# Layer-3 edge stage of a graph network: collecting, adding and rescaling moved one step further behind the weighing, with a third buffer of weighed rows

## The chip, the cores and the metric

The kernel runs on one core of a Trainium2 chip. The metric is the device time of one execution in microseconds (us). The kernel before was timed three times: 1791.8, 1793.45 and 1800.47 us, median 1793.45 us. One more execution was profiled.

## What is computed

Four graph layers over 3125 nodes with 256 features, joined by residual connections. The graph has 53125 edges, sorted by destination. The part around the change is the last layer, a GATv2 attention layer with 4 heads of 64 features:

```
x_l = x @ W_l.T ; x_r = x @ W_r.T
s = leaky_relu(x_l[src] + x_r[dst] + edge_attr @ W_e.T)      # per edge, 4 x 64
alpha = einsum(s, att)                                       # per edge and head
amax = segment_max(alpha, dst) ; ex = exp(alpha - amax[dst])
denom = segment_sum(ex, dst)
out = segment_sum(ex/denom * x_l[src], dst)
```

Each node also has an edge to itself whose attributes are the mean of its edges' attributes.

## The kernel before, in words

The edges lie in tiles of 128. A tile of edges that touches two tiles of destination nodes is worked on once for each, which gives 440 **items** (ITEMS); each item belongs to one of 25 node tiles. The stage that the change touches (lines 1822 to 2361) runs over the items in three units: a **pair** (2 items, one *step* `s`), a **quad** (4 items, `q`, one every two steps, 110 in all) and a **group** (20 items, `g`, one every ten steps, 22 in all). Every engine has its own loop over the steps 0 to LAST_STEP (239); each loop names, with `quads_at(s, lag)` and `groups_at(s, lag)`, what it does for which quad or group in that step. So the order of the work on each engine is written out by hand, and a "step" is the same number on all engines, though the engines need not be in it at the same time.

What is done, with the step in which it stands:

- POOL gathers the rows `x_l[src]` of an item by an indirect DMA into one of 44 slots of `arena` (L1954). A slot may be written again when the quad that lay in it has been weighed by DVE and by ACT.
- SP loads places, edge attributes, one-hot matrices (`load_onehots`, L1979, quad q at step 2q+13, waiting until quad q-4 has been collected) and masks.
- PE, `sums(s)`: sums of the pair in PSUM banks 0 to 3, matmuls L2027, L2030 and, except in every fourth step, L2033. In the steps with s % 4 == 3 DVE adds the gathered rows instead (`fill`, L2211).
- ACT, `bend(s)` (L2126, L2127): copies the sums into `soft`. DVE, `scale_soft(q)` (step 2q+2, L2202) and `reduce_soft(q)` (step 2q+3, L2222): the logits of the quad.
- Once per group: DVE `mask`, `scans`, `states` (10g+14), `top(g)` (10g+16, lines 2262 to 2282), `deposit(g)` (10g+18); PE `turn`, `spread_ends`, `carry`, `turn_back(g)` (10g+17); ACT `weights(g)` (10g+17), which makes the shares and `factor`, the factor by which an unfinished node tile has to be rescaled when its maximum grows.
- **Weighing**, step 2q+18: DVE `weigh(q)` (L2313, heads 0 and 1) and ACT `beside(q)` and `shares_beside(q)` (L2172, L2178) write the weighed rows into `weighted`, which holds 8 items, so two quads. Both wait until quad q-2 has been collected.
- **Collecting**, PE `collect(t)` (L2096): one matmul pair per item, one-hot matrix times weighed rows, into bank 5 + t % 3. Items 4q and 4q+1 at step 2q+19, 4q+2 and 4q+3 at step 2q+20, after that step's sums. It waits for the weighing of the quad and, because there are three banks, for the addition of item t-3.
- **Adding**, DVE `add(t)` (L2327): items 4q and 4q+1 at step 2q+20, before and behind `scale_soft`; items 4q+2 and 4q+3 at step 2q+21, before and behind `fill`. Each addition waits for the one before it.
- **Rescaling**, DVE `rescale(g)` (L2299, L2301), from group 1 on, at step 10g+19, behind that step's `reduce_soft`. It waits for all additions of the groups before, then reads the 20 node-tile numbers of group g from SBUF into registers of its engine (`item_tiles`, the register load L1202), which the additions of the group then use as well.

DVE's loop in the kernel before, cut to these:

```
for q in quads_at(s, 20): add(4 * q)
for q in quads_at(s, 21): add(4 * q + 2)
if filled_by_dve(s) and s < PAIR_STEPS: fill(s)
for q in quads_at(s, 2): scale_soft(q)
for q in quads_at(s, 20): add(4 * q + 1)
for q in quads_at(s, 21): add(4 * q + 3)
for q in quads_at(s, 3): reduce_soft(q)
for g in groups_at(s, 19):
    if g >= 1: rescale(g)
```

and behind them `own_scale`, `own_dot`, `mask`, `scans`, `states`, `top`, `deposit`, and `weigh(q)` last. The "own" functions do the same for the edges of the nodes to themselves, 8 pairs of node tiles at the start of the stage and 5 at its end (PE `own_sums`, lines 2045 to 2056).

In rescale the order is: wait for `factored3` (L2293), wait for `added3` (L2294), load the registers (L2296, recorded as L1202), then L2299.

## Time and profile before

| what | us |
|---|---|
| median of three runs | 1793.45 |
| the three runs | 1791.8, 1793.45, 1800.47 |
| the profiled execution | 1799.29 |
| its span from first to last instruction | 1797.5 |

The profile lists for each engine what it executed and, in square brackets, how long it had been idle before and whose work ended the idle time. "issue" stands where nothing that the profile shows ended it. PE is TensorE, PEld its weight loads, DVE VectorE, ACT ScalarE, POOL GpSimd, SP SyncE. An engine's name with a q behind it (DVEq) is its sequencer: waits, register loads and register arithmetic, which are not counted as busy time. L2327 is line 2327 of the kernel. An instruction can start some 0.08 us before the listed end of the one ahead of it on its engine; the rows show it.

### The profile page before, as it was taken

Reading aid. Unit: us, or ns where it says so; the run is one execution under the profiler, and the core shown is the slowest. Engines: PE = TensorE matmul, PEld = TensorE weight load, DVE = VectorE, ACT = ScalarE, POOL = GpSimd, SP = SyncE. Lnnn points to the kernel's source line nnn. Section 1 sums busy time; section 2 is a strip of 40 time slices with the busy share of each in tenths; the row PEclk is TensorE's granted clock in tenths of the full one; section 3 lists DMA queues with packets and bytes.
Section 4 is the critical chain, followed back from the end, with each engine's and each line's share of the span. In section 5 each row is a group of like instructions: output and inputs, shape, how many; then the busy total and the mean of one; then the engine's idle time right before and its main releaser. Section 6 shows DMA issues by size and latency. Waiting matters only on the chain. (4 is left out here: it accounts for less than half of the span.)

```text
span 1797.5 us, 35998 instructions
## 1 busy us (share of the span) xinstructions
PE 1412.2 (79%) x8216; PEld 950.9 (53%) x8216; DVE 1353.7 (75%) x3436; ACT 749.9 (42%) x2366; POOL 996.7 (55%) x1049
## 2 busy tenths in 40 slices
PE   5388287577767787877655979999999999999987
PEld 5377275333333333433443556777777677776642
DVE  6699778555555555555757956899999999999877
ACT  4033185411111111111354734565656555655555
POOL 2266000477777777777017246777777777777400
PEclk9755557877787776687886989999999999999995
DMA  3299001577777777787334354666666677666432
GB/s 89 89 295 297 6 13 45 155 229 220 221 227 225 224 210 234 216 230 210 108 99 86 107 155 116 180 191 194 190 194 195 191 193 198 192 191 195 129 92 77
DMA packets 308877, 301.32 MB, mean 168 GB/s; under 512 B 167438, under 2 KB 233801, under 8 KB 308704
## 3 DMA queue, kind: packets, MB, share of 16 engines
q1 hardware_dynamic: 249424, 165.21, 31.9%
q0 software_dynamic: 43472, 117.09, 23.8%
q10 hardware_dynamic: 15808, 17.04, 2.8%
q8 instruction: 67, 1.10, 0.3%
q14 instruction: 106, 0.87, 0.2%
HBM read 223.98 MB, written 75.14 MB: 166 GB/s over the span
## 5 line engine op out<-in xcount | busy, mean ns | idle before, releaser
L1954 POOL DMA_INDIRECT arena<-l_table,src_idx x440 | 465.3, 1057 | 218.2 <-issue 99.9
L1214 POOL DMA_INDIRECT arena<-gcn_table,arena x416 | 396.4, 953 | 285.9 <-POOLq L1072 154.3
L1326 PE MATMUL banks<-arena,onehot 128*128 x880 | 364.3, 547 | 148.3 <-DVE onehot L1338 54.1
L1376 DVE TENSOR_TENSOR acc<-acc,banks 128x272 f32 x440 | 192.6, 438 | 213.0 <-PE banks L1326 205.9
L1326 PEld LDWEIGHTS banks<-arena,onehot 128*128 128x128 f32 x880 | 192.4, 249 | 291.2 <-issue 264.5
L2126 ACT ACTIVATE x<-banks 128x512 f32<-128x512 f32 (+1 forms) x233 | 138.1, 593 | 276.3 <-PE banks L2033 135.0
L1276 ACT ACTIVATE place_ring<-banks,ones 128x512 bf16<-128x512 f32 x110 | 75.6, 687 | 421.0 <-PE banks L1308 419.0
L2027 PE MATMUL banks<-xr_parts,place_ring 128*128 x1320 | 218.8, 277 | 17.9 <-DMA place_ring<-places_d 9.1
L2172 ACT ACTIVATE x<-arena,wbuf 128x64 f32<-128x64 f32 x880 | 222.2, 341 | 2.3 <-PE banks L2096 1.5
L2327 DVE TENSOR_TENSOR acc<-acc,banks 128x264 f32 x440 | 185.0, 421 | 26.3 <-DVE acc L2327 14.4
L2033 PE MATMUL banks<-arena,ident 128*128 128x260 f32 x660 | 200.4, 386 | 0.0
L2027 PEld LDWEIGHTS banks<-xr_parts,place_ring 128*128 128x128 bf16 x1320 | 125.4, 98 | 80.8 <-issue 27.1
L2202 DVE TENSOR_TENSOR x<-x,tile_col 128x1040 f32<-128x1040 f32 (+2 forms) x123 | 144.9, 1178 | 21.1 <-ACT x L2127 21.1
L1338 DVE TENSOR_SCALAR onehot<-iota_b,place_cols 128x128 f32<-128x128 bf16 x440 | 134.7, 307 | 21.1 <-issue 9.0
L2096 PE MATMUL banks<-x,onehot 128*128 128x264 f32 x448 | 125.5, 401 | 18.8 <-issue 9.9
L2222 DVE TENSOR_REDUCE wbuf<-x 128x16 f32<-128x1040 f32 x110 | 135.1, 1228 | 0.1
L2096 PE MATMUL banks<-x 128*128 128x264 f32 x432 | 118.5, 395 | 14.3 <-issue 10.1
L2030 PE MATMUL banks<-we_parts,place_ring 128*128 128x260 bf16 x440 | 120.6, 274 | 0.3 <-DMA place_ring<-attr_parts_d 0.3
L2096 PEld LDWEIGHTS banks<-x,onehot 128*128 128x128 f32 x448 | 81.0, 192 | 44.4 <-issue 33.0
L2033 PEld LDWEIGHTS banks<-arena,ident 128*128 128x128 f32 x660 | 100.0, 191 | 5.3
L2096 PEld LDWEIGHTS banks<-x 128*128 128x128 f32 x432 | 77.1, 190 | 36.8 <-issue 26.2
L823 PE MATMUL banks<-node_parts,arena 128*128 128x50 bf16 x1320 | 78.2, 214 | 21.6 <-ACT xr_parts L761 11.5
(397 smaller groups left out, 2266.6 us busy)
## 6 DMA issues: line engine op xcount, KB each, us to landing
onehots_d<-onehot SPq DMA_DIRECT2D x110, 256.0 KB, 2.7
onehot<-onehots_d SPq DMA_DIRECT2D x56, 256.0 KB, 3.4
acc<-src_rows_d SPq DMA_DIRECT2D x55, 256.0 KB, 4.4
acc<-dst_rows_d SPq DMA_DIRECT2D x55, 256.0 KB, 5.2
places_d<-place_ring SPq DMA_DIRECT2D x110, 128.0 KB
place_ring<-places_d SPq DMA_DIRECT2D x110, 128.0 KB
place_ring<-attr_parts_d SPq DMA_DIRECT2D x440, 32.0 KB
x<-onehots_d SPq DMA_DIRECT2D x54, 256.0 KB
```

What stands on the lines that cost most here:

```text
L1214: pool.indirect_dma_start(edge_ring[:, e % ROWS_KEPT, 0:FEAT], None, gcn_table, bass.IndirectOffsetOnAxis(ap=edge_src[:, e:e + 1], axis=0) ...
L1326: pe.matmul(bank[u % ACC_BANKS][:, 0:GCN_COLS], onehot[:, u, :], edge_ring[:, bass.ds(slots_at[t % G], 1), :].rearrange("p a f -> p (a f)" ...
L1376: dve.tensor_tensor(into, into, bank[t % ACC_BANKS][:, 0:GCN_COLS], ALU.add).then_inc(added1, 1)
L1954: pool.indirect_dma_start(slots[:, t % SLOTS, :], None, l3_table, bass.IndirectOffsetOnAxis(ap=src_idx[:, t:t + 1], axis=0)).then_inc(rows ...
L2027: pe.matmul(into, places, xr_parts[:, bass.ds(tiles[t // G][t % G], 1), k, :].rearrange("p a f -> p (a f)"), start=(k == 0), stop=False)
L2033: ins = pe.matmul(into, ident[:], slots[:, t % SLOTS, :], start=False, stop=True)
L2096: pe.matmul(bank[5 + t % 3][:, 0:OUT_COLS], onehots_of(q)[:, t % 4, :], weighted[:, t % 8, :], start=True, stop=True).then_inc(collected3, 1)
L2126: act.activation(into[:, :, :, 0:HEAD_DIM], sums[:, :, 0:FEAT].rearrange("p i (h d) -> p i h d", h=HEADS), ACT.Relu)
L2172: act.activation(weighted[:, t % 8, d], slots[:, t % SLOTS, d], ACT.Identity, scale=shares3[:, g % 2, 4 * k + j, hd:hd + 1])
L2202: return dve.tensor_tensor(rows, rows, att_cols.unsqueeze(1).broadcast_to([P, n, L3_COLS]), ALU.mult)
L2222: dve.tensor_reduce(edge_logits[:, g % 2, :, 4 * k:4 * k + 4].rearrange("p h i -> p i h"), soft[:, q % 2, :, :].rearrange("p i (h d) -> p ...
L2327: dve.tensor_tensor(into, into, bank[5 + t % 3][:, 0:OUT_COLS], ALU.add).then_inc(added3, 1)
```

## The change

Collecting, adding and rescaling stand one step later. The weighed rows have three quads of room instead of two: two where they were, the third in `arena` behind the 44 slots, which is made longer (12496 columns instead of 11440). The weighing waits for quad q-3 to be collected instead of q-2. To make room in SBUF, the item masks `starts`, `keeps` and `lasts` become one tensor `item_steps`, and `loop_attr`, `we_ext`, `xl_linear`, `carry3`, `fall`, `falls` and `factor` lie in it; the instructions that use them are the same. The diff, cut to its core:

```diff
+ARENA = 48 * 260 + 16
...
-        starts = sb("starts", [IPB, BLOCKS, P])
-        keeps = sb("keeps", [IPB, BLOCKS, P])
-        lasts = sb("lasts", [IPB, BLOCKS, P])
+        item_steps = sb("item_steps", [P, 3 * BLOCKS * P])
+        starts, keeps, lasts = [item_steps[0:IPB, i * BLOCKS * P:(i + 1) * BLOCKS * P].rearrange("p (b e) -> p b e", b=BLOCKS)
+                                for i in range(3)]
...
-        arena = sb("arena", [P, SLOTS * L3_COLS])
+        arena = sb("arena", [P, ARENA])
...
-        loop_attr = sb("loop_attr", [P, NODE_TILES, EDGE_DIM])
+        loop_attr = item_steps[:, 1024:1024 + NODE_TILES * EDGE_DIM].rearrange("p (t e) -> p t e", e=EDGE_DIM)
...
-        slots = arena[:, :].rearrange("p (s f) -> p s f", s=SLOTS)
+        slots = arena[:, 0:SLOTS * L3_COLS].rearrange("p (s f) -> p s f", s=SLOTS)
...
-        weighted = xs[:, 2080:2080 + 8 * OUT_COLS].rearrange("p (u f) -> p u f", u=8)
+        weighted = [part.rearrange("p (u f) -> p u f", u=4) for part in (
+            xs[:, 2080:2080 + 4 * OUT_COLS], xs[:, 2080 + 4 * OUT_COLS:2080 + 8 * OUT_COLS],
+            arena[:, SLOTS * L3_COLS:SLOTS * L3_COLS + 4 * OUT_COLS])]
...
-        factor = sb("factor", [P, HEADS])
+        factor = item_steps[:, 1440:1440 + HEADS]
...
-        LAST_STEP = 2 * (QUADS - 1) + 21
+        LAST_STEP = 2 * (QUADS - 1) + 22
...
 # PE
-                    for q in quads_at(s, 19):
+                    for q in quads_at(s, 20):
                         collect(4 * q)
                         collect(4 * q + 1)
-                    for q in quads_at(s, 20):
+                    for q in quads_at(s, 21):
                         collect(4 * q + 2)
                         collect(4 * q + 3)
...
 # ACT (beside) and DVE (weigh)
-                    if q >= 2:
-                        act.wait_ge(collected3, 4 * q - 4)
+                    if q >= 3:
+                        act.wait_ge(collected3, 4 * q - 8)
...
 # DVE
                 for s in range(LAST_STEP + 1):
-                    for q in quads_at(s, 20):
+                    for q in quads_at(s, 21):
                         add(4 * q)
-                    for q in quads_at(s, 21):
+                    for q in quads_at(s, 22):
                         add(4 * q + 2)
                     if filled_by_dve(s) and s < PAIR_STEPS:
                         fill(s)
                     for q in quads_at(s, 2):
                         scale_soft(q)
-                    for q in quads_at(s, 20):
+                    for q in quads_at(s, 21):
                         add(4 * q + 1)
-                    for q in quads_at(s, 21):
+                    for q in quads_at(s, 22):
                         add(4 * q + 3)
                     for q in quads_at(s, 3):
                         reduce_soft(q)
-                    for g in groups_at(s, 19):
+                    for g in groups_at(s, 20):
                         if g >= 1:
                             rescale(g)
```

## Rows read from the trace of the kernel before

**Rows 1.** The page: busy time of the engines, share of the span, instructions.
```profile
PE 1412.2 (79%) x8216; PEld 950.9 (53%) x8216; DVE 1353.7 (75%) x3436; ACT 749.9 (42%) x2366; POOL 996.7 (55%) x1049
```

**Rows 2.** Busy time by stretch: PE, PEld, DVE, ACT, POOL, then TensorE's granted clock.
```profile
1122.00:1126.00 4.00, 3.37 (x12) 2.49 (x13) 2.22 (x4) 1.08 (x5) 3.09 (x4) 0.57 0.39 104
...
1151.00:1672.00 521.00, 490.01 (x2985) 371.10 (x2983) 493.75 (x1013) 310.87 (x1227) 384.95 (x367) 1.00 0.70 193
```

**Rows 3.** Waits of DVE from 1151 to 1672 us: total us, times, longest.
```profile
DVE acc L2327 <- DVE acc L2327: 9.7, 46, 0.2
DVE acc L2299 <- issue: 8.9, 19, 0.8
DVE banks L2211 <- PE banks L2030: 3.1, 9, 0.4
```

**Rows 4.** Waits of PE in the same stretch.
```profile
PE banks L2096 <- issue: 18.1, 27, 1.1
...
PE banks L2096 <- DVE acc L2327: 4.8, 9, 0.5
```

**Rows 5.** Timeline of DVE around one rescaling in the steady part: start, duration, instruction.
```profile
1293.98 0.42 DVE L2327 TENSOR_TENSOR acc<-acc,banks 128x264 f32 x1
1294.32 1.23 DVE L2222 TENSOR_REDUCE wbuf<-x 128x16 f32<-128x1040 f32 x1
1296.00 0.42 DVE L2299 TENSOR_TENSOR acc<-acc,factor 128x256 f32 x1 [0.46 <-issue]
```

**Rows 6.** DVE's sequencer around the same rescaling: duration in ns, first and last start.
```profile
L2294 DVEq EVENT_SEMAPHORE  x1: 21/21/21, 1294.4 to 1294.4; - x1
L1202 DVEq TENSOR_LOAD <-item_tile x1: 1355/1355/1355, 1294.5 to 1294.5; - x1
```

**Rows 7.** The last rescaling (group 21): timeline of DVE, then the register load.
```profile
1722.83 0.43 DVE L2327 TENSOR_TENSOR acc<-acc,banks 128x264 f32 x1 [0.21 <-DVE acc L2327]
1724.86 0.43 DVE L2299 TENSOR_TENSOR acc<-acc,factor 128x256 f32 x1 [1.60 <-issue]
...
L1202 DVEq TENSOR_LOAD <-item_tile x1: 1353/1353/1353, 1723.4 to 1723.4; - x1
```

**Rows 8.** Groups of instructions on DVE, 1140 to 1728 us: all rescalings.
```profile
L2299 DVE TENSOR_TENSOR acc<-acc,factor 128x256 f32 x21 | 8.9, 426 | 10.9 <-issue 10.9
```

**Rows 9.** Timeline at a step after a top: DVE weighs and adds, PE collects.
```profile
1310.54 1.05 PE L2096 MATMUL banks<-x,onehot 128*128 128x264 f32 x4
...
1315.88 0.67 DVE L2313 TENSOR_TENSOR x<-arena,wbuf 128x512 f32<-128x512 f32 x1
1316.47 0.41 DVE L2327 TENSOR_TENSOR acc<-acc,banks 128x264 f32 x1
...
1316.64 1.13 PE L2096 MATMUL banks<-x 128*128 128x264 f32 x4 [1.00 <-issue]
```

**Rows 10.** Timeline at the first collecting: PE, ACT, then DVE.
```profile
1120.87 1.13 PE L2096 MATMUL banks<-x,onehot 128*128 128x264 f32 x4 [2.42 <-ACT x L2178]
1122.63 0.83 PE L2027 MATMUL banks<-xr_parts,place_ring 128*128 x3 [0.64 <-issue]
...
1126.03 1.05 PE L2096 MATMUL banks<-x,onehot 128*128 128x264 f32 x4
...
1119.88 0.57 ACT L2126 ACTIVATE x<-banks 128x512 f32<-128x512 f32 x1
...
1126.78 0.43 DVE L2327 TENSOR_TENSOR acc<-acc,banks 128x264 f32 x1 [2.56 <-PE banks L2096]
1127.77 1.23 DVE L2222 TENSOR_REDUCE wbuf<-x 128x16 f32<-128x1040 f32 x1
```

**Rows 11.** End of the stage: the last addition on DVE.
```profile
1740.90 0.43 DVE L2327 TENSOR_TENSOR acc<-acc,banks 128x264 f32 x1 [0.21 <-DVE acc L2327]
```

**Rows 12.** The page's DMA issues: loads of one-hots, KB each, median us to landing.
```profile
onehot<-onehots_d SPq DMA_DIRECT2D x56, 256.0 KB, 3.4
```

More of the change, by code:

```diff
@@ L653, in _ @@
                 c.link(dve.tensor_tensor(tmp, cur, dst_ext[:, :, 0:P], ALU.not_equal))
[L654 removed]
+                c.link(dve.scalar_tensor_tensor(out=starts, in0=tmp, scalar=-BIG, in1=on, op0=ALU.mult, op1=ALU.mult))
                 c.link(dve.tensor_tensor(tmp, cur, dst_ext[:, :, 2:P + 2], ALU.not_equal))
[L656 to L659 removed]
+                c.link(dve.tensor_tensor(lasts, tmp, on, ALU.mult))
+                c.link(dve.tensor_scalar(keeps, lasts, -1.0, 1.0, ALU.mult, ALU.add))
+                c.mark(dve.tensor_reduce(item_least[:, 0, :], starts, X_AXIS, ALU.min))
+                c.link(dve.tensor_reduce(item_least[:, 1, :], keeps, X_AXIS, ALU.min))
                 dve.sem_inc(cols_ready, 1)
@@ L692, in _ @@
                 pe.wait_ge(s0.out_free, 2 + NODE_TILES)
-                for n, rows in enumerate((loc, on, lasts[:], src_f, hi_f)):
+                for n, rows in enumerate((loc, on, lasts, src_f, hi_f)):
                     for b in range(BLOCKS):
@@ L1850, in build @@
         picked3 = sb("picked3", [ROWS, 2, G])
-        carry3 = sb("carry3", [ROWS, 2])
-        fall = sb("fall", [HEADS, 1])
-        falls = sb("falls", [HEADS, HEADS])
-        factor = sb("factor", [P, HEADS])
+        carry3 = item_steps[0:ROWS, 1460:1462]
+        fall = item_steps[0:HEADS, 1450:1451]
+        falls = item_steps[0:HEADS, 1452:1452 + HEADS]
+        factor = item_steps[:, 1440:1440 + HEADS]
         acc_zero = sem("acc_zero")
@@ L2052, in own_sums @@
                             pe.matmul(into[:, 0:L3_COLS], ident_b[:], xr_parts[:, t, k, :], start=(k == 0), stop=False)
-                        pe.matmul(into[:, 0:L3_COLS], own_attr(o)[:, j * P:(j + 1) * P], we_ext[:], start=False, stop=False)
+                        pe.matmul(into[:, 0:L3_COLS], own_attr(o)[:, j * P:(j + 1) * P], we_ext, start=False, stop=False)
                         pe.matmul(into[:, 0:FEAT], ident[:], h[:, t, :], start=False, stop=False)
@@ L2082, in turn_back @@
                         pe.wait_ge(falls_ready, g)
-                        pe.matmul(bank[4][:, 368:368 + HEADS], ones[0:HEADS, :], falls[:], start=True, stop=True)
+                        pe.matmul(bank[4][:, 368:368 + HEADS], ones[0:HEADS, :], falls, start=True, stop=True)
                     pe.transpose(bank[4][:, 208:208 + ROWS], diff, ident[0:ROWS, 0:ROWS])
@@ L2095, in collect @@
                         pe.wait_ge(own_bent, OWN_FIRST)
-                    pe.matmul(bank[5 + t % 3][:, 0:OUT_COLS], onehots_of(q)[:, t % 4, :], weighted[:, t % 8, :], start=True, stop=True
+                    pe.matmul(bank[5 + t % 3][:, 0:OUT_COLS], onehots_of(q)[:, t % 4, :], weighted[t // 4 % 3][:, t % 4, :], start=True, stop=True
                               ).then_inc(collected3, 1)
@@ L2171, in beside @@
                             d = slice(hd * HEAD_DIM, (hd + 1) * HEAD_DIM)
-                            act.activation(weighted[:, t % 8, d], slots[:, t % SLOTS, d], ACT.Identity,
+                            act.activation(weighted[t // 4 % 3][:, j, d], slots[:, t % SLOTS, d], ACT.Identity,
                                            scale=shares3[:, g % 2, 4 * k + j, hd:hd + 1])
@@ L2279, in top @@
                             dve.wait_ge(weights_in, g)
-                        dve.tensor_scalar(falls[:], ident[0:HEADS, 0:HEADS], fall[:], None, ALU.mult).then_inc(falls_ready, 1)
+                        dve.tensor_scalar(falls, ident[0:HEADS, 0:HEADS], fall, None, ALU.mult).then_inc(falls_ready, 1)
                     dve.wait_ge(topped3, g + 1)
@@ L2298, in rescale @@
                     rows = acc[:, at, 0:FEAT].rearrange("p a (h d) -> p (a h) d", h=HEADS)
-                    dve.tensor_tensor(rows, rows, factor[:].unsqueeze(2).broadcast_to([P, HEADS, HEAD_DIM]), ALU.mult)
+                    dve.tensor_tensor(rows, rows, factor.unsqueeze(2).broadcast_to([P, HEADS, HEAD_DIM]), ALU.mult)
                     sums = acc[:, at, FEAT:FEAT + HEADS].rearrange("p a h -> p (a h)")
-                    dve.tensor_tensor(sums, sums, factor[:], ALU.mult).then_inc(rescaled3, 1)
+                    dve.tensor_tensor(sums, sums, factor, ALU.mult).then_inc(rescaled3, 1)
                     dve.wait_ge(rescaled3, g)
```

35 lines of the change are left out of this document (15 added, 20 removed).

## The prediction

> **What bounds the kernel now.** The page comes first: over the whole span PE is busy 79% and DVE 75% [rows 1], which names no bound, because the stages differ. So I cut out the steady part of the stage that is changed, 1151 to 1672 us, in the view of busy time by stretch: PE 490.0 us, DVE 493.8 us of 521, ACT 311, POOL 385, TensorE's clock granted in full [rows 2]. Two engines at 94 and 95% look like a tie. Who holds whom is read from the waits. PE waits 18.1 us before the collecting matmuls for no recorded reason and 4.8 us there for an addition [rows 4]; looked at one by one, the first kind ends where DVE finishes a weighing (at 1316.55 the weighing ends, at 1316.64 PE goes on [rows 9]). So PE waits for DVE some 23 us. DVE waits for PE 3.1 us in all, always before fill [rows 3]. Its other idle time is its own: 9.7 us in 46 gaps of 0.21 us between one addition and the next, which waits for it, and 8.9 us in 19 gaps before the rescaling [rows 3]. Together that is 22 of the 27 us in which it is idle. **DVE's own list of instructions sets the pace of this stage**, and PE's waits are what it has left over.
>
> The gap before the rescaling needs a closer look, since the rescaling is moved. DVE's sequencer passes the wait for the last addition at 1294.4, as that addition ends (1293.98 + 0.42), and then loads 20 tile numbers into registers for 1.355 us, from 1294.5 on [rows 5, 6]. The rescaling can't start before, and starts at 1296.00, 1.60 us behind the end of the addition. In that time DVE runs the reduction of the same step, already queued (1294.32 to 1295.55), so that only 0.46 us of the load shows as idle [rows 5]. The last rescaling has no reduction over it: there are no quads left to reduce. There the addition ends at 1723.26, the load takes 1.353 us, and the rescaling starts at 1724.86: again 1.60 us, and this time all of it is idle [rows 7].
>
> **The change part by part.**
>
> *Rescaling one step later: +22.7 us.* In the kernel before, the rescaling stands in an odd step (10g+19): addition, fill or nothing, addition, reduction, rescaling. In the changed one it stands in an even step (10g+20): addition, scaling of soft, addition, rescaling. There is no reduction in an even step. Its wait for the additions is now met by the addition directly ahead of it, and nothing is queued between the two that could run under the load. That is the order of rows 7, for every group. The gap grows from 0.465 us (10.9 us over 21 rescalings, less the last one's 1.60, over 20 [rows 7, 8]) to 1.60 us. The sum is 20 x 1.135 = 22.7 us; group 21 pays it already. The reduction is not dropped, it just runs elsewhere and covers nothing. Behind the waiting rescaling are the weighing of the step and the additions of the next; POOL waits for the weighing to reuse slots, PE for the additions. DVE has no slack into which this could sink (3.1 us of waits on PE in 521 us, and these before fills of step 10g+19, not in the steps behind the rescaling). As bounds: if a little still covers it, 18 us; if PE, held up by it, makes the next fill late as it does now in every second group, 22.7 + 10 x 0.4 = 27 us.
>
> *Collecting one step later: 0.* Before, the first collection of an odd step waits for the weighing that ends the step before. Now it finds its quad weighed two steps ago. But of the two collections of each step the second waits, through the three banks, for the first addition that DVE makes in that same step, before as after. In rows 9 the weighing ends at 1316.55 and that addition at 1316.88; the two collections take 1.13 us where unhindered ones take 1.05, so the second was waiting for the addition as well. With the change the first one is done early, the second starts when it did, and PE arrives at its next sums at the same moment. The 18.1 us of rows 4 mostly change their name, from issue to the addition. What could at best come back is what DVE waits for PE, 3.1 us [rows 3]; I take 0.
>
> The trace shows a gap that repeats with every group on DVE, the saturated engine: 19 times before the rescaling, and it ends with a register load [rows 3, 6]. The Trainium skill (Perfetto Trace Analysis, Optimization Strategy) says that such a repeating bubble can mean too few buffers for the next tile. By that rule the third quad of room would close it and the sum would be a gain of some 9 us instead of a loss; by the rows no buffer is waited for there.
>
> *The looser wait of the weighing, the third buffer, shared SBUF: 0.* No row has a weighing of DVE that waits for a collection [rows 3], so loosening it gives nothing. The tensors that move keep their instructions and their counts.
>
> *SP's queue: 0.* The load of a quad's one-hots waits for quad q-4, which is collected one step later, and holds back the attribute loads behind it. Those wait for sums of the following step anyway. The quad is used one step later too, so 7 steps of 2.86 us (15 groups from 1296.00 to 1724.86 [rows 5, 7]) stand against a landing of 3.4 us [rows 12].
>
> *Start of the stage: -2 us.* PE stands still for 2.42 us before the first collection, for ACT's first shares, and then starts the sums of step 20 at 1122.63, at a granted clock of 0.57, a mean between the levels of 1.2 and 2.4 GHz [rows 2, 10]. With the change these sums come first; they need only ACT's bend of step 18, which ends at 1120.5 [rows 10]. They start 2 us earlier, and DVE, which waits 2.56 us for the collection behind them, reaches its reduction at 1127.77 that much earlier. If the clock does not fall, another 1.5 us (the sums take from 1122.63 to 1126.03, 3.4 us, and times 0.57 that is 1.9); if DVE is held by something else, 0. I take 2. Bounds 3.5 and 0.
>
> *End of the stage: +1.3 us.* One step more is drained. Its two additions run back to back at 0.64 us each (0.43 and a gap of 0.21 [rows 11]) and stand behind the last own sums. Bounds 0 and 2 us.
>
> *Sum:* 22.7 + 0 - 2 + 1.3 = +22 us. On the profiled execution's own 1799.29 us that is 1821.3. That execution lay 5.8 us above the median of the runs, so in terms of the median it is 1793.45 + 22 = **1815.5 us**, 1.2% slower.
>
> **The rivals.**
>
> *The load stays hidden.* If DVE's sequencer ran the load under the addition or the scaling ahead of it, the gap would stay at 0.46 us and only -2 + 1.3 would be left: 1793 us, no change that can be told. For it: loads and arithmetic are on different parts of the engine. Against it: the load starts only after the wait for the last addition, in rows 6 and rows 7 alike, and in the new order that is the instruction just ahead. The Trainium skill (Advanced Engine Details and Errata, Sequencer Loop) says that further instructions can be read and queued while the sequencer works on a control instruction; by that rule the weighing behind the rescaling could be ready early, yet it would still run behind it in order, and rows 7 show nothing run under the load. Chance 12%.
>
> *The other side: PE's waits were the price, and the lag removes them.* Place: the collecting matmuls. Price: up to 18.1 + 4.8 us in 521 [rows 4], over the whole stage some 25 us, so 1769 us, and with the rescaling's load against it about 1790. It decides if PE, not DVE, sets the pace, that is if DVE's waits for PE were of the size of PE's for DVE; they are 3.1 against 23. Or if both the load stayed hidden and the 3.1 us and the start came back in full: 1786. Chance 4%.
>
> *The longer stall lets TensorE's clock fall.* PE would be held 1.1 us longer per group. After 2.42 us of standing still the clock was 0.57 for 4 us [rows 2, 10], at which a step of sums takes 1.5 us more, by the working above. Paid in every group: 20 x 1.5 = 30 us more at worst, half of it if PE's present slack takes some: 1830 to 1846. Against it: PE has a step of sums to do while DVE stalls, so I expect it to stand still for about 1 us, as in rows 9, where the clock stayed full. Chance 6%.
>
> **How the numbers follow.** Forecast 78%, with a range of its own of 1810 to 1822 (terms between +17 and +28, runs that differ by some 5 us). Load hidden 12%, other side 4%, clock 6%. Faster by over 0.5%, about what a measurement of this kernel can tell from no change, means below 1784.5: 4%. Slower by over 0.5%, above 1802.4: 78 + 6 = 84%. Within: 12%. The range for 8 in 10 leaves out the hidden load and the other side and most of the clock: 1804 to 1829, down to a cover of about half, up to the start of the clock's case.
>
> **What the profile of the changed kernel would show.** Right: before L2299, 21 gaps of about 1.6 us, some 33 us in all instead of 10.9, with the load behind the wait for the addition; a group of ten steps longer by 1.1 us; DVE's busy time unchanged; PE's waits before collecting not smaller in sum, but now ended by an addition. Wrong: if that gap is still near 0.5 us, the load was hidden; if PE's idle time fell and the period of a group with it, PE had been the bound; if the clock in the steady part is below 1.00, the third rival.

## The result, and the profile after

| | before | after |
|---|---|---|
| median, us | 1796.51 (4 runs, 1791.8 to 1800.47) | 1820.36 (4 runs, 1817.3 to 1822.65) |
| the profiled execution, us | 1799.29 | 1822.65 |
| its span, us | 1797.5 | 1820.9 |

The time after is 1.014 times the time before, 95% interval 1.0111 to 1.0168: the change makes the kernel 1.4% slower. The forecast was 1.2%.

The page of the kernel after, span and busy time, against [rows 1]:

```profile
span 1820.9 us, 35997 instructions
...
PE 1413.6 (78%) x8216; PEld 952.2 (52%) x8216; DVE 1351.6 (74%) x3436; ACT 750.3 (41%) x2366; POOL 1004.2 (55%) x1049
```

The counts of instructions are the same on every engine. PE, DVE and ACT are busy within 2.1 us of before; POOL's 7.5 us more belong to the same 1049 instructions, and it is idle for 45% of the span. On DVE, whose busy time fell by 2.1 us, all of the 23.4 us of span are idle time. Where DVE is idle is told by its waits from the tenth reduction to the last one (1123 to 1714 us), total, times, longest. Three lines lie between the old and the new numbers in DVE's loop: L2302 is the rescaling, L2330 the addition, L2214 fill, L2099 the collection.

```profile
DVE acc L2302 <- issue: 32.3, 20, 1.9
DVE acc L2330 <- DVE acc L2330: 11.5, 51, 0.6
DVE banks L2214 <- PE banks L2033: 4.0, 11, 0.9
DVE acc L2330 <- PE banks L2099: 0.2, 1, 0.2
```

The first line is the change. Over the same ten-step groups it reads 9.3 us in 20 gaps before (the stretch of [rows 3] is shorter and holds 19 of them). The timeline of DVE of the kernel after shows one of the 20 gaps, to be held against [rows 5]; the sequencer's load stands below it, in a fence of its own, against [rows 6]:

```profile
1295.67 1.23 DVE L2205 TENSOR_TENSOR x<-x,tile_col 128x1040 f32<-128x1040 f32 x1
1296.82 0.42 DVE L2330 TENSOR_TENSOR acc<-acc,banks 128x264 f32 x1
1298.85 0.42 DVE L2302 TENSOR_TENSOR acc<-acc,item_steps 128x256 f32 x1 [1.60 <-issue]
1299.19 0.16 DVE L2304 TENSOR_TENSOR acc<-acc,item_steps 128x4 f32 x1
1299.38 0.69 DVE L2316 TENSOR_TENSOR x<-arena,wbuf 128x512 f32<-128x512 f32 x1
```

```profile
L1203 DVEq TENSOR_LOAD <-item_tile x1: 1358/1358/1358, 1297.4 to 1297.4; - x1
```

The addition ends at 1297.24, the load runs from 1297.4 for 1.358 us, and DVE executes nothing until it is done. Before, the reduction lay over the same load. Of the 21 gaps of the kernel after, 20 are between 1.59 and 1.62 us and one is 1.95.

PE's waits of the kernel after in the same stretch, against [rows 4]:

```profile
PE banks L2099 <- DVE acc L2330: 43.8, 63, 2.5
PE banks L2030 <- ACT x L2130: 6.3, 9, 0.8
```

PE waited before its collections for 20.0 us with no recorded reason and 7.4 us for an addition when the same stretch of the kernel before is read (1128 to 1699 us). Now it is 43.8 us, all of it for an addition. PE waits more, and for the same engine as before: DVE.

The end of the stage is the second place. Busy time by stretch of the kernel after, columns as in [rows 2], 6 us each, from the last steps with sums on:

```profile
1706.00:1712.00 6.00, 3.30 (x14) 1.62 (x12) 4.22 (x7) 4.89 (x21) 0.00 (x0) 1.00 0.13 44
1712.00:1718.00 6.00, 4.17 (x11) 2.55 (x12) 5.30 (x13) 0.34 (x3) 0.00 (x0) 0.50 0.12 45
1718.00:1724.00 6.00, 6.00 (x18) 3.47 (x16) 0.88 (x4) 0.19 (x1) 0.00 (x0) 0.50 0.01 3
1724.00:1730.00 6.00, 6.00 (x21) 3.71 (x22) 3.79 (x10) 3.03 (x12) 0.00 (x0) 0.57 0.12 44
```

The kernel before at the same place of its work:

```profile
1694.00:1700.00 6.00, 3.61 (x9) 2.37 (x10) 5.28 (x11) 3.90 (x17) 0.00 (x0) 0.67 0.18 44
1700.00:1706.00 6.00, 5.79 (x23) 3.28 (x23) 3.23 (x9) 0.36 (x1) 0.00 (x0) 0.76 0.14 48
...
1706.00:1712.00 6.00, 6.00 (x34) 3.98 (x33) 3.81 (x10) 2.92 (x12) 0.00 (x0) 1.00 0.13 44
```

TensorE's granted clock falls in both kernels when the sums have run out and PE does little but collections, which wait for DVE. Before, it is a mean of 0.67 and 0.76 for 12 us, a mixture of the two levels of 2.4 and 1.2 GHz; after, it is at the lower one, 0.50, for 12 us and mixed for 6 more. In the third of these stretches PE is busy without a break, most of it on the own sums, at half speed, and DVE is busy for 0.88 of 6 us: here, for once, PE is what the others wait for. The addition behind those sums waits 6.49 us for PE in the kernel after, and waited 3.09 us in the kernel before; first the row of the kernel before:

```profile
1707.09 0.43 DVE L2327 TENSOR_TENSOR acc<-acc,banks 128x264 f32 x1 [3.09 <-PE banks L2096]
...
1725.40 0.43 DVE L2330 TENSOR_TENSOR acc<-acc,banks 128x264 f32 x1 [6.49 <-PE banks L2099]
```

**Where the 23.4 us are.** I took four marks in DVE's list that both kernels have: the zeroing of `acc` ahead of the stage, the tenth reduction, the last (110th) reduction, and the first zeroing of the stage that follows.

| stretch | before, us | after, us | difference | of which forecast |
|---|---|---|---|---|
| start of the execution to zeroing `acc` | 1050.5 | 1047.6 | -3.0 | - |
| to the tenth reduction (start of the stage) | 77.3 | 75.4 | -1.9 | -2 |
| to the last reduction (steady part) | 570.9 | 591.0 | +20.0 | +22.7 |
| to the next stage (end of the stage) | 43.0 | 51.2 | +8.2 | +1.3 |
| from there to the end | 55.8 | 55.8 | 0.0 | 0 |

The first line is none of the change's: over the profiled executions of all kernels of this study this mark lay between 1043.5 and 1050.5 us. Two spans can differ by up to 7 us for that reason alone; below I compare stretches of the stage.

### The profile page after: what moved, and what is told of

Its sections match the earlier page's. It is cut to its first block and busy times, and to the rows that moved or that the text cites. A ratio compares the mean times of both kernels' runs of the same rounds, so it can differ in the third digit from the quotient of the medians.

```text
span 1820.9 us, 35997 instructions
## 1 busy us (share of the span) xinstructions
PE 1413.6 (78%) x8216; PEld 952.2 (52%) x8216; DVE 1351.6 (74%) x3436; ACT 750.3 (41%) x2366; POOL 1004.2 (55%) x1049
## 5 line engine op out<-in xcount | busy, mean ns | idle before, releaser
L1957 POOL DMA_INDIRECT arena<-l_table,src_idx x440 | 471.6, 1072 | 227.5 <-issue 100.7
L1327 PE MATMUL banks<-arena,onehot 128*128 x880 | 356.7, 538 | 157.4 <-DMA arena<-in_edge_attr 65.8
L2330 DVE TENSOR_TENSOR acc<-acc,banks 128x264 f32 x440 | 185.0, 420 | 31.5 <-PE banks L2099 16.7
L2175 ACT ACTIVATE x<-arena,wbuf 128x64 f32<-128x64 f32 x592 | 149.5, 341 | 3.0 <-PE banks L2099 2.6
L2099 PE MATMUL banks<-x,onehot 128*128 128x264 f32 x304 | 88.5, 400 | 19.2 <-DVE acc L2330 19.0
L2099 PE MATMUL banks<-x 128*128 128x264 f32 x288 | 83.6, 399 | 14.9 <-DVE acc L2330 14.7
L824 PEld LDWEIGHTS banks<-node_parts,arena 128*128 128x128 bf16 x1320 | 70.5, 114 | 26.1 <-issue 20.0
L366 PE MATMUL banks<-wbuf,arena 128*128 128x2 f32 (+2 forms) x300 | 79.6, 384 | 2.3
```

The source lines that it names most:

```text
L824: pe.matmul(bank[slot][:, u * VALS:(u + 1) * VALS], pick_places[:, slot, 0, e], node_parts[:, part, :], start=(part == 0), stop=(part == 2))
L1327: pe.matmul(bank[u % ACC_BANKS][:, 0:GCN_COLS], onehot[:, u, :], edge_ring[:, bass.ds(slots_at[t % G], 1), :].rearrange("p a f -> p (a f)" ...
L1957: pool.indirect_dma_start(slots[:, t % SLOTS, :], None, l3_table, bass.IndirectOffsetOnAxis(ap=src_idx[:, t:t + 1], axis=0)).then_inc(rows ...
L2099: pe.matmul(bank[5 + t % 3][:, 0:OUT_COLS], onehots_of(q)[:, t % 4, :], weighted[t // 4 % 3][:, t % 4, :], start=True, stop=True).then_inc ...
L2175: act.activation(weighted[t // 4 % 3][:, j, d], slots[:, t % SLOTS, d], ACT.Identity, scale=shares3[:, g % 2, 4 * k + j, hd:hd + 1])
L2330: dve.tensor_tensor(into, into, bank[5 + t % 3][:, 0:OUT_COLS], ALU.add).then_inc(added3, 1)
```

## The experiments

Each kernel was timed in turns with the kernel before on the same chip. "Gap" is the usual one among the first 20 rescalings, "period" the mean distance from one rescaling to the next over these 20, "end" the stretch from the last reduction to the next stage. Where the load stands early and there is no lag, one gap of the 20 is 0.36 to 0.38 us, and the last of all, with no reduction over the load, stays at 1.17 us.

| kernel | median, us (runs) | ratio to before, 95% | gap before rescaling, us | period, us | end, us |
|---|---|---|---|---|---|
| before | | 1 | 0.45 | 28.50 | 43.0 |
| after | 1820.36 (4) | 1.014 [1.0111, 1.0168] | 1.60 | 29.49 | 51.2 |
| bare load, no lag | 1813.64 (4) | 1.0097 [1.0066, 1.0128] | 1.60 | 29.50 | 43.0 |
| buffers, no lag | 1794.53 (10) | 0.9985 [0.997, 1.0001] | 0.45 | 28.53 | 43.0 |
| lag, load covered | 1804.83 (6) | 1.0055 [1.0034, 1.0075] | 0.45 | 28.66 | 49.8 |
| load ahead of the waits, no lag | 1796.39 (10) | 1.0002 [0.9986, 1.0018] | 0 to 0.15 | 28.47 | 45.1 |
| after, with filler matmuls | 1816.17 (4) | 1.0118 [1.0095, 1.0142] | 1.60 | 29.51 | 46.2 |
| both loads early, no lag | 1785.88 (6) | 0.9945 [0.9924, 0.9967] | 0 to 0.14 | 28.05 | 43.2 |
| all three, no lag | 1781.12 (5) | 0.9935 [0.9913, 0.9956] | 0 to 0.14 | 27.86 | 42.3 |
| lag, all three, load at the scaling | 1798.81 (10) | 1.0011 [0.999, 1.0032] | 0.21 | 28.49 | 50.8 |
| lag, one line | 1794.66 (10) | 1.0006 [0.9989, 1.0024] | 0.21 | 28.35 | 49.7 |
| lag, all three, load behind the reduction | 1784.87 (10) | 0.9951 [0.9928, 0.9974] | 0.21 | 27.94 | 48.8 |
| all three, no lag, again | 1781.9 (6) | 0.9929 [0.9899, 0.996] | 0 to 0.14 | 27.88 | 42.5 |
| lag, all three, filler | 1785.6 (10) | 0.9947 [0.9927, 0.9967] | 0.21 | 27.94 | 45.6 |

The median of the kernel before was 1795.91 us beside the first four experiments (21 runs), 1796.48 beside the next four (16) and 1796.26 beside the last four (27).

**Is it the load that lost its cover, or the lag?** Two kernels part them. The first leaves the kernel before as it is and only takes the cover away: the rescaling stands ahead of the reduction of its step.

```diff
 # kernel before, DVE
-                    for q in quads_at(s, 3):
-                        reduce_soft(q)
                     for g in groups_at(s, 19):
                         if g >= 1:
                             rescale(g)
+                    for q in quads_at(s, 3):
+                        reduce_soft(q)
```

> The kernel before with one thing moved: the rescaling stands ahead of the reduction of its own step instead of behind it. No lag, no third buffer. Theory A (the loss is the register load of the rescaling, which has lost the work that covered it): the gap before the rescaling grows from 0.46 to 1.6 us in 20 groups, a pair of groups takes 58.9 to 59.2 us instead of 57.0, and the whole is 20 to 25 us slower than the kernel before, as much as the full change. Theory B (the loss comes from the lag itself, the third buffer or its place in SBUF): the kernel stays within 3 us of the kernel before. If the long fall of TensorE's clock at the end of the stage follows from the longer stall, it shows here as well (granted clock 0.5 to 0.6 over 12 to 16 us behind the rescaling of group 20); if it comes from the later collecting, it does not.

Measured: 1.0097, period 29.50 us, where the kernel after has 29.49. Its waits of DVE, 1128 to 1700 us:

```profile
DVE acc L2299 <- issue: 30.7, 19, 1.9
DVE acc L2327 <- DVE acc L2327: 10.2, 48, 0.2
```

Nothing is collected or added later here, no buffer is changed, and the steady part loses 19 x 0.99 = 18.8 us all the same; between the marks used above it takes 590.9 us, where the kernel after takes 591.0 and the kernel before 570.9. Its end is the end of before, clock included. So the uncovered load by itself makes the steady loss. The median is 17.7 us above that of the kernel before, less than the 20 to 25 expected; the interval, 12 to 23 us, reaches into them.

The second kernel keeps the change's buffers, its place in SBUF and its looser waits, but collects, adds and rescales in the steps of before.

```diff
 # kernel after; the same on PE (collect), and for all adds of DVE
-                    for q in quads_at(s, 20):
+                    for q in quads_at(s, 19):
                         collect(4 * q)
...
-                    for g in groups_at(s, 20):
+                    for g in groups_at(s, 19):
                         if g >= 1:
                             rescale(g)
```

> The changed kernel with all lags put back to those of before; the third quad of room, the looser wait of the weighing and the shared SBUF stay. Theory A: nothing waited for that buffer, so the time is the kernel before's within 2 us, the gap before the rescaling 0.46 us. Theory B (room or its place costs or gains): more than 5 us away from the kernel before.

Measured: 0.9985 [0.997, 1.0001], period 28.53, end 43.0. The third quad of room and the shared SBUF cost nothing and give nothing.

**Give the cover back to the lagged kernel.** In the step of a rescaling the scaling of soft, 1.23 us long, stands behind the second addition, where it can run under the load.

```diff
 # kernel after, DVE
+                    covers = bool(groups_at(s, 20))
                     for q in quads_at(s, 2):
-                        scale_soft(q)
+                        if not covers:
+                            scale_soft(q)
...
                     for q in quads_at(s, 22):
                         add(4 * q + 3)
+                    for q in quads_at(s, 2):
+                        if covers:
+                            scale_soft(q)
```

> The changed kernel, lag and buffers as they are, but in the steps with a rescaling the scaling of soft stands behind the second addition, just ahead of the rescaling, so that it can run under the load. Theory A: the gap falls from 1.6 to about 0.46 us, one more gap of 0.21 us between the two additions appears per group, 20 x (1.14 - 0.21) = 18.6 us come back, and with the shorter stall the clock at the end of the stage holds, another 3 to 6 us: the kernel before's time within 4 us. Theory B (the lag itself costs): it stays over 10 us slower than the kernel before. Rival C (the lag is a gain once the load is covered): more than 5 us faster than the kernel before.

Measured: the gap is 0.45 us again and the period 28.66 (0.16 above before: the two additions now touch, with 0.21 us between them). But the time is 1.0055, some 9 us above before, more than I had expected. The marks say where: the end takes 49.8 us instead of 43.0. Busy time by stretch of this kernel there:

```profile
1690.00:1696.00 6.00, 3.31 (x16) 1.85 (x13) 5.00 (x10) 4.69 (x21) 0.00 (x0) 0.98 0.18 44
1696.00:1702.00 6.00, 4.78 (x13) 2.80 (x14) 5.33 (x12) 0.77 (x4) 0.00 (x0) 0.50 0.13 45
1702.00:1708.00 6.00, 6.00 (x17) 3.74 (x18) 0.26 (x2) 0.41 (x1) 0.00 (x0) 0.50 0.01 3
```

The clock is at 0.50 for 12 us, as after, with the load covered. So the loss at the end belongs to the lag, not to the load. The other profiles agree: in the seven profiles without the lag the clock is at its lower level for less than 7 us at the end of the stage, in the five with the lag and without the filler matmuls of the next experiment for more than 10 us.

**How much of the end is the clock?** Two matmuls on data that is there anyway, into a bank of the sums which is free by then, stand behind each of the six collections of the steps 220 to 222. They are 12 matmuls more, whose results nobody uses.

```diff
 # kernel after, PE
+                def filler(s):
+                    if PAIR_STEPS <= s < PAIR_STEPS + 3:
+                        if s == PAIR_STEPS:
+                            pe.wait_ge(bent3, PAIR_STEPS)
+                        pe.matmul(bank[3][:, 0:FEAT], ident[:], h[:, 0, :], start=True, stop=True)
+                        pe.matmul(bank[3][:, 0:FEAT], ident[:], h[:, 0, :], start=True, stop=True)
...
                         collect(4 * q)
+                        filler(s)
```

> The changed kernel with matmuls without use added on TensorE in steps 220 to 222 (two behind each collecting, into PSUM bank 3, which nobody reads any more), where it otherwise stands still between collectings. Nothing else is changed; the register load stays bare. In the profile of the changed kernel the clock is 0.5 from about 1712 to 1729 us, and from the rescaling of group 20 to the end of the stage it is 53.3 us against 47.0 before. Theory A (at the end the lag costs by the clock, which falls when PE has next to nothing to do there, now for one step more): the clock holds in that stretch or falls for less than 7 us, the stretch is 47 to 49 us, and the whole is 4 to 7 us faster than the changed kernel, 17 to 20 us slower than the one before. Rival (the end is longer because of the order of work, not the clock): the stretch stays at 51 us or more.

Measured: 1.0118 against 1.014, intervals that overlap; the profile is what decides. Busy time by stretch of this kernel:

```profile
1712.00:1718.00 6.00, 4.43 (x21) 3.55 (x20) 4.60 (x10) 2.16 (x10) 0.00 (x0) 1.00 0.17 46
1718.00:1724.00 6.00, 6.00 (x32) 4.22 (x31) 2.33 (x8) 1.77 (x7) 0.00 (x0) 1.00 0.00 1
```

The clock stays at 1.00, PE runs 32 matmuls in the stretch in which the kernel after runs 18, and the end takes 46.2 us instead of 51.2. So 5.0 us of it are the clock. The 3.2 us by which it is still longer than before are about one step at the pace of this stretch: from the last reduction (step 221) to the last rescaling the kernel before takes 26.2 us for 8 steps, 3.3 us each, and this one 29.0 us for 9 steps, 3.2 us each. The division of the 8.2 us has one weak side: the kernel before has a fall of the clock of its own in its 43.0 us, and no run put the filler into it. If that fall costs it something, the step more costs as much more than 3.2 us, and the longer fall that much less than 5.0.

**Can the load be moved where it costs nothing?** In the kernel before, it is placed behind two semaphore waits that it has no need of.

```diff
 # kernel before, rescale
-                    dve.wait_ge(factored3, g)
-                    dve.wait_ge(added3, g * G)
                     if g not in tiles:
                         tiles[g] = item_tiles(dve, g * G, G)
+                    dve.wait_ge(factored3, g)
+                    dve.wait_ge(added3, g * G)
```

> The kernel before with the register load of the rescaling ahead of its two waits instead of behind them; it then starts when the sequencer has passed on the reduction, not when the last addition has ended. Theory A (the load's start is set by the wait for the addition): it starts 0.3 to 0.4 us earlier and the gap falls from 0.46 to about 0.1 us, 6 to 8 us over 20 groups. Rival (the start is set by the reduction being passed on, and the wait was met anyway): no change, within 2 us.

Measured: the gap is down to 0 to 0.15 us (0.36 once), and the time is the same (1.0002). Its waits of DVE, 1128 to 1700 us:

```profile
DVE banks L2211 <- PE banks L2030: 13.0, 28, 0.9
DVE acc L2327 <- DVE acc L2327: 11.0, 52, 0.2
DVE acc L2299 <- issue: 0.5, 2, 0.4
```

The 9 us left L2299 and came back as 8.6 us before fill (4.4 before, 13.0 now). Both theories had missed that. Its end takes 45.1 us, 2.1 more than before: the clock is low there for as long as before but later, when PE has its own sums to do, busy for the whole of the 6 us from 1700 us on at a granted clock of 0.62. Removing DVE's stall makes PE the later of the two, and PE has a load of its own: the same 20 tile numbers, at the head of the sums of step 10g. Sequencers of this kernel around one of them, PE's and DVE's:

```profile
L1202 PEldq TENSOR_LOAD <-item_tile x1: 1360/1360/1360, 1289.0 to 1289.0; - x1
L1202 DVEq TENSOR_LOAD <-item_tile x1: 1347/1347/1347, 1289.2 to 1289.2; - x1
```

and the timeline of PE there:

```profile
1288.73 1.13 PE L2096 MATMUL banks<-x 128*128 128x264 f32 x4
1290.64 0.53 PE L2027 MATMUL banks<-xr_parts,place_ring 128*128 x3 [0.78 <-ACT x L2127]
```

The idle time is put down to ACT, but the load runs until 1290.36 and PE goes on 0.28 us later. That reading is an inference until the load is moved. So the next kernel moves PE's load too, between the sums and the collections of the step before, where PE has collections to wait for anyway.

```diff
 # on top of the kernel above, PE
                 def sums(s):
-                    if 2 * s % G == 0:
-                        tiles[2 * s // G] = item_tiles(pe, 2 * s, G)
+                    if s == 0:
+                        tiles[0] = item_tiles(pe, 0, G)
...
+                    if 2 * (s + 1) % G == 0 and s + 1 < PAIR_STEPS:
+                        tiles[2 * (s + 1) // G] = item_tiles(pe, 2 * (s + 1), G)
                     for q in quads_at(s, 19):
                         collect(4 * q)
```

> The kernel before with both register loads of a group moved under work: DVE's ahead of its waits (as in the run with the load first, where the gap went but DVE then waited for PE before fill, 13.0 us instead of 4.4), and PE's, 1.36 us, from the start of step 10k to the step before, between its sums and its collectings, where the array has queued work. Theory A (with DVE's gap gone, PE's own load is what makes fill late): the waits before fill fall below 4 us and 0.45 to 0.6 us per group come back, 9 to 12 us faster than the kernel before. Rival (PE's load is hidden anyway, fill is late for the collectings): no faster than the kernel before, waits before fill stay at 10 us or more.

Measured: 0.9945, period 28.05. The waits before fill are back to 4.5 us, a little over the "below 4" expected. And the waits of PE for ACT are gone. This is the line of the kernel before, 1128 to 1690 us; the kernel with DVE's load moved has the same 7.3 us in 9 gaps, and the one with both moved has no such line:

```profile
PE banks L2027 <- ACT x L2127: 7.3, 9, 0.9
```

So these 7.3 us were PE's own load. DVE's load moved alone is worth nothing, both together 0.45 us a group. PE's load moved alone was not run.

A third repair takes up the 0.21 us between an addition and the one right behind it [rows 3]. In odd steps without fill and rescaling the reduction is put between the two.

```diff
 # on top of it, DVE
+                    apart = not filled_by_dve(s) and not any(groups_at(s, 19))
                     for q in quads_at(s, 21):
-                        add(4 * q + 3)
+                        if not apart:
+                            add(4 * q + 3)
                     for q in quads_at(s, 3):
                         reduce_soft(q)
+                    for q in quads_at(s, 21):
+                        if apart:
+                            add(4 * q + 3)
```

> As the run with both loads moved, and in steps where two additions touch (odd steps without fill and without rescaling, 45 of them) the reduction goes between them, so that the second need not stand still 0.21 us for the first. Theory A (DVE's own list sets the pace as long as PE has 20 us of waits): another 45 x 0.21 = 9.5 us, 18 to 21 us faster than the kernel before. Rival (PE, whose collecting waits for the addition that now comes later, becomes the bound): the 9.5 us come back as waits for PE, and it is no faster than the run with both loads moved.

Measured: 0.9935 [0.9913, 0.9956], and 0.9929 [0.9899, 0.996] when the same kernel was run again on another chip: some 15 us faster than before, less than the expectation. The waits of DVE of this kernel, 1120 to 1680 us:

```profile
DVE banks L2213 <- PE banks L2030: 6.6, 20, 0.9
DVE acc L2329 <- DVE acc L2329: 6.3, 30, 0.2
```

Some 20 gaps of 0.21 us went (52 to 30), of which about half came back before fill. The expectation had counted 45. The list of DVE shows why: from the tenth to the last reduction 40 of the 50 gaps before a quad's fourth addition are gone, but in 20 places the addition that was moved behind the reduction now touches the first addition of the next step, and the 0.21 us is paid there. Against the two repairs alone the third is seen in the period (28.05 to 27.86) and not in the medians, whose intervals overlap.

**Does the lag pay once nothing stalls?** That is what could still speak for the change: its third quad of room might be worth something when DVE is no longer held up. The first try put DVE's load ahead of the scaling of step 10g+20.

```diff
 # kernel after; PE's load and the reduction as above
+                    for g in groups_at(s, 20):
+                        if g >= 1:
+                            tiles[g] = item_tiles(dve, g * G, G)
                     for q in quads_at(s, 2):
                         scale_soft(q)
```

> The changed kernel (lag, third buffer) with the same three repairs: DVE's register load ahead of the scaling of step 10g+20, PE's load a step earlier, the reduction between two additions that touch. Theory A (the lag itself gives nothing in the steady part and costs at the end of the stage): the period of a group equals that of the run without lag and the same repairs within 0.15 us, and the whole is 3 to 8 us slower than that run. Rival C (the lag pays once DVE's stalls are gone): a shorter period by 0.3 us or more, faster than that run by over 5 us.

Measured: 1.0011. It tells nothing on the question, since the load was badly placed. Its waits of DVE, 1120 to 1690 us:

```profile
DVE x L2207 <- issue: 10.7, 15, 1.0
```

L2207 is the scaling: it stood in the queue behind the load and was issued late. The next two kernels put the load a step earlier, behind the reduction of step 10g+19, the first as the only edit to the kernel after, the second with all three repairs.

```diff
 # kernel after, DVE
                     for q in quads_at(s, 3):
                         reduce_soft(q)
+                    for g in groups_at(s, 19):
+                        if g >= 1:
+                            tiles[g] = item_tiles(dve, g * G, G)
                     for g in groups_at(s, 20):
                         if g >= 1:
                             rescale(g)
```

> The changed kernel with DVE's register load issued one step earlier, behind the reduction of step 10g+19, under which it can run; the rescaling stays where the change put it. Theory A: the gap before the rescaling goes from 1.6 us to nothing (0.2 us at most, for the addition ahead of it), a group takes 28.2 to 28.5 us instead of 29.5, and 20 to 24 us come back; what is left against the kernel before is the end of the stage with its low clock, 5 to 8 us, less what the gap of 0.46 us gives: within 6 us of the kernel before. Rival: if the lag cost something in the steady part too, a group stays above 28.8 us and the kernel 10 us or more slower than the one before.

> As the run that put all three repairs on the changed kernel, but with DVE's load behind the reduction of step 10g+19. There it stood ahead of the scaling and held that up (10.7 us in 15 gaps), so that the run did not tell whether the lag pays once DVE's stalls are gone. Theory A (the lag gives nothing in the steady part): a group takes 27.7 to 28.0 us, as in the run without lag (27.86), and the whole is 5 to 9 us slower than that run for the end of the stage. Rival C (the lag pays once DVE's stalls are gone): below 27.5 us per group and faster than the run without lag.

> The run with all three repairs and no lag once more, beside its lagged twin on the same chip: 27.86 us per group and 15 to 19 us faster than the kernel before, as the first time. It is the best kernel so far if the lag does not pay.

Measured: the one line takes the kernel after from 1.014 to 1.0006 [0.9989, 1.0024]. All of the change's loss but a few microseconds at the end hung on where one register load stands. The timeline of DVE around a rescaling of that kernel:

```profile
1284.71 1.24 DVE L2205 TENSOR_TENSOR x<-x,tile_col 128x1040 f32<-128x1040 f32 x1
1285.86 0.42 DVE L2330 TENSOR_TENSOR acc<-acc,banks 128x264 f32 x1
1286.50 0.43 DVE L2302 TENSOR_TENSOR acc<-acc,item_steps 128x256 f32 x1 [0.21 <-DVE acc L2330]
```

What is left is the 0.21 us by which an addition or rescaling starts behind the end of the one whose semaphore it waits for. The stage, from zeroing `acc` to the next stage, takes 691.2 us in this profile and 691.2 in that of before (717.5 after): 2.8 us won in the steady part and 3.8 at the start, 6.7 lost at the end (49.7 against 43.0). Of the 3.8 at the start about half is not the lag's: in this execution the clock did not fall there, in that of before it did (0.57 in [rows 2]). One and the same kernel, all three repairs without the lag, took 74.2 us for this stretch with the clock full and 77.1 us in its second profile, in which the clock fell.

With all three repairs the lagged kernel reaches 0.9951, the kernel without the lag 0.9929 on the same chip. The medians are 3.0 us apart, where 5 to 9 were expected, and the intervals overlap, so the runs don't rank the two. Their profiles do in part: the periods are 27.94 and 27.88 us, the ends 48.8 and 42.5. The kernel without the lag is 14.4 us faster than before, just short of the 15 to 19 expected. The lag gives nothing in the steady part, even when no load is left to hold DVE.

The last kernel adds the filler matmuls to the lagged kernel with all repairs.

> The lagged kernel with all three repairs and the load behind the reduction, plus the matmuls without use in steps 220 to 222. Theory A: the granted clock holds at the end of the stage, 4 to 6 us faster than its twin without the filler and 0 to 4 us slower than the run without lag. Rival C (the lag pays, and only the clock hid it): faster than the run without lag by more than 3 us.

Measured: 0.9947, no different from 0.9951 by the runs; the 4 to 6 us expected over its twin did not show. In the profile the clock stays at 1.00 through the end, which takes 45.6 us instead of 48.8. A gain of 3 us is less than these runs resolve, so whether the filler pays is open. The lowest medians stay those of the kernel without the lag, 1781.12 and 1781.9 us.

## Why the prediction was right, and where it was off

**What bounds the kernel: right.** DVE's list sets the pace. PE's waits before the collections grew from 27.4 to 43.8 us when DVE's gaps grew by 23.0, and now end with an addition, as forecast. The bare load without the lag shows it from the other side. It is nearer to a tie than the working made it look, which set 3.1 us of waits of DVE against 23 of PE: taking DVE's 9 us of gaps away brought nothing until PE's load went too. The working had left out PE's third kind of wait, 7.3 us in 9 gaps before its sums put down to ACT, which the experiments showed to be PE's own load.

**Rescaling one step later, +22.7 us: right in cause, 2.7 us too large.** The gaps grew by 23.0 us (9.3 to 32.3), as worked out. The steady part grew by 20.0. The difference is found by going through DVE's list group by group, from the tenth to the last reduction: idle time before fill 5.7 us before and 4.0 after (-1.7), before weighing 0 and 0.7 (+0.7), and DVE's busy time 540.3 and 538.4 us (-1.9) for the same 1112 instructions of the same mean durations, so they overlap their neighbours a little more. 23.0 - 1.7 + 0.7 - 1.9 is 20.1. The first of these is PE, which gets 1.1 us more per group to be ready for fill; the working had both named these waits and left them unspent. Why the overlaps grew stays open. The same price, 18.8 us over 19 groups, is paid without the lag. Group 21's gap was bare in both.

**Collecting later, looser waits, third buffer, SBUF sharing, SP's queue: 0, right.** The buffers alone measured 0.9985. The Trainium skill (Perfetto Trace Analysis, Optimization Strategy) says that a bubble that repeats can mean too few buffers. That was not the cause here: with a third buffer and no lag the gap was still 0.45 us, and moving a register load took it to 0.15 us or less.

**Start of the stage, -2 us: right.** It measured -1.9. The sums of step 20 start 70.1 us behind the zeroing of `acc` instead of 72.1, and the clock fell in both. Between single profiles this stretch varies by more than that, with the clock: where it fell, 77.1 to 78.0 us without the lag and 75.4 and 75.8 with it; where it did not, 74.2 to 75.3 and 73.3 to 73.6.

**End of the stage, +1.3 us: mis-sized, +8.2.** This is the term that missed, far outside its bounds of 0 and 2. I had counted one more step of two additions. The step more to drain costs some 3.2 us, a whole step at the pace of the drain, not the two additions alone. And some 5.0 us are the clock, which the forecast had looked at only in the steady part and at the start. That the clock was already at 0.67 and 0.76 at this place in the kernel before could have been read there: a window over the last steps, not only over the first and the middle ones.

**The rivals.** The load did not stay hidden: no gap was under 1.59 us. The Trainium skill (Advanced Engine Details and Errata, Sequencer Loop) says that further instructions can be read and queued while the sequencer works on a control instruction. No row here shows that this helps: what ran on DVE under a load had been handed over ahead of it (the reduction in [rows 5]), and the 15 scalings that stood behind one came late by 10.7 us. PE's waits for weighings and additions were not the price: the lag did not lower their sum, and with DVE's gap covered it brought no gain. The third rival's clock did fall for longer, but once in the execution, at the end of the stage, not in every group, and by the lag, not by the longer stall: with the load covered or early it fell as well, and with the bare load and no lag the end is that of before, 43.0 us.

**The sum** came within 2 us of both differences (+22 against +23.9 between the medians and +23.4 between the spans), with +6.9 at the end, -2.7 in the steady part, and -3.0 from ahead of the stage that is scatter. So its closeness is partly two errors of opposite sign.

## What to carry to other kernels

When a step of a hand-written order is moved, look for the instructions of its engine's sequencer that it takes along, register loads above all, and ask what is queued ahead of them in the new place: a load hides only under work handed over before it. Place such a load behind a long instruction and ahead of any wait that it doesn't need, on every engine that has one, since the second engine's load may take the place of the first. A lag by a step is also paid where the pipeline drains, and there the clock of TensorE has to be read, not only in the steady part.

## What the runs showed of the hardware that was not expected

- **A register load holds its engine for longer than an addition of 128x264.** 20 values take 1.34 to 1.38 us on DVE in all profiles and 1.36 to 1.41 on PE, the addition 0.42 us. No instruction of DVE that stood behind it was seen to start before its end; where 15 scalings stood behind one, they came late by 10.7 us in all.
- **Idle time can bear another's name.** PE's gap of 0.78 us was recorded as ended by ACT; moving PE's load and nothing else took away all 7.3 us that PE had seemed to wait for ACT there, and DVE's waits before fill went from 13.0 to 4.5 us (1128 to 1690 us in the second).
- **The clock can fall without a long standstill.** In the lagged kernel with one line more, no gap of PE from 1677 us to the fall, between 1683 and 1684 us, was over 0.80 us; the clock was then 0.50 for over 16 us. In the kernel after, the gaps ahead were the same and the fall came between 1712 and 1713 us, some 1 us into a standstill of 2.48 us; the clock was then 0.50 for 17 us. In the kernel with the bare load and no lag, PE stood still for 3.02 us up to 1712.15 us, the fall came between 1712 and 1713 us, and the clock was full again within 8 us. What counts in the stretches that fell is not settled by these runs; that PE had little but collections to do and waited between them is common to all, and 12 matmuls more kept it at 1.00.
